# One-hot masks of the first graph layer stored and loaded back in the second; layer norm's small operations for two tiles at once

## The chip, the cores and the metric

The kernel runs on one core of a Trainium2 chip. The metric is the device time of the whole program in microseconds, taken as the median of several runs. The kernel before has a median of 3148.76 us over three runs (3148.06 to 3152.65).

## What is computed

Ten thousand rows of 512 numbers go through a layer norm, two graph attention layers of four heads with 256 columns each, and a last product back to 512 columns, which is added to the input. Then a second layer norm feeds a mixture of eight experts, whose gates go through eight Sinkhorn steps.

```python
def gat_conv(x, src, dst, W, att_src, att_dst, bias):
    h = (x @ W).reshape(N, HEADS, HID)
    a_src = jnp.sum(h * att_src, axis=-1)
    a_dst = jnp.sum(h * att_dst, axis=-1)
    e = jax.nn.leaky_relu(a_src[src] + a_dst[dst], NEG_SLOPE)
    m = jax.ops.segment_max(e, dst, num_segments=N)
    e = jnp.exp(e - m[dst])
    s = jax.ops.segment_sum(e, dst, num_segments=N)
    alpha = e / (s[dst] + 1e-16)
    msg = alpha[:, :, None] * h[src]
    out = jax.ops.segment_sum(msg, dst, num_segments=N)
    return out.reshape(N, HEADS * HID) + bias

h = jax.nn.relu(gat_conv(_layernorm(x), src, dst, W1, ..., b1))
h = jax.nn.relu(gat_conv(h, src, dst, W2, ..., b2))
x = x + (h @ fcW + fcb)
x = x + ffn(_layernorm(x))          # Sinkhorn gates, top 1250 rows of each expert, 8 products 512 x 512
```

The edges are the same in both graph layers. `_layernorm` takes mean and variance of a row with an epsilon of 1e-5.

## The kernel before

The 10000 nodes are 79 tiles of 128 (the last has 16 rows). A first stage makes `h` of the first graph layer for every tile. `gat_layer(0)` and `gat_layer(1)` then go over the 79 tiles. In each of them every engine runs its own loop over steps `i`, with the order written out by hand, and semaphores hold the loops together.

Edges are sorted by target node, so a tile's edges are a short list: up to 128 in a first list and up to 32 in a second. GpSimd gathers the rows of the source nodes by index (L844): attention terms up to 14 tiles ahead (`att_of`), the rows of `h` four tiles ahead (`rows_of`). SyncE loads the tile's own rows (`own_rows`, L677), in the second layer also rows of `x` (L685), and stores results (`store`).

Per tile, VectorE makes two masks (`masks`, L1852 and L1853): `hot`, 128 x 128, compares each edge's target with the column number; `hot_q`, 128 x 256, does it for the second list. TensorE takes the masks as weights: `own_sums` (L1335, L1336) for the share of the node itself, `sums` (L1315 to L1317) for the sum of messages per node. ScalarE scales the gathered rows (`messages`, L1038, L1041) and rounds them into `msg_hi` (L1045); VectorE makes the remainder `msg_lo` (`low_messages`, L1861, L1864). VectorE's `gather` (L1884) adds the own rows; TensorE transposes them (`turn`, L1302); ScalarE and VectorE split the result into `act_hi` (`high`, L1055) and `act_lo` (`low`, L1896); TensorE multiplies by the weights (`product`, L1275 to L1277 in the first layer, three parts; L1286 to L1291 in the second, two parts).

Softmax weights are found for a batch of tiles at a time, eight in all late batches (`BATCHES`): `pack_terms`, `shift_terms`, `find_shares` and `keep_shares` stand at the end of four consecutive VectorE steps, with transposes on TensorE and an `Exp` on ScalarE between them.

In the second layer the layer norm follows the product. For the tile before (`i - 1`) VectorE's step holds `residual` (L1922), `spread_of` (`bn_stats` L1926, `bn_aggr` L1928, epsilon L1930) and, near its end, `scale_of` (`scales`, L1933 to L1939, four operations on one column with a drain between them). The power -0.5 in between is made by GpSimd (`power`, L875), which places it among its gathers. ScalarE applies scale and bias (`normalised`, L1066); SyncE then stores the tile to `out` and `xn_rows` (L696, L697). The result lies in one of four buffers, `result_of(t)`.

The order in the second layer, step `i`: TensorE does `product(i, 0)`, `turn(i + 1)`, `own_sums(i + 2)`, transposes of a batch, `product(i, 1)`, `sums(i + 2)`. VectorE does `residual(i - 1, 1)`, `gather(i + 1)`, `spread_of(i - 1)`, `residual(i, 0)`, `low_messages(i + 2)`, `low(i + 1)`, `own_shares(i + 2)`, `scale_of(i - 1)`, `masks(i + 3)`, stages of a batch. ScalarE does `messages(i + 2)`, `high(i + 1)`, the `Exp` of a batch, `normalised(i - 1)`. SyncE does `x_rows(i + 1)`, `own_rows(i + 3)`, `store(i - 1)`.

Afterwards the routing (Sinkhorn steps, ranks) and the experts run; the change does not touch them.

Of the kernel before, what the change touches and what calls it, by code (L numbers as in the profile page):

```python
# [13 lines left out]
P = 128  # L14
N = 10000
E = 20000
D = 512
# [87 lines left out]
def gnn_ffn_kernel(nc, x, src, dst, W1, att_src1, att_dst1, b1, W2, att_src2, att_dst2, b2, fcW, fcb,  # L105
                   gate_w, experts, out):
    ctx = ExitStack()
    with ctx:
# [13 lines left out]
        att_rows = [dram(f"att_rows{n}", (NPAD, ATT)) for n in (1, 2)]  # L122

# [175 lines left out]
        hot = sbg("hot", [P, 2, P], F32R)  # L299
        hot_q = sbg("hot_q", [P, 2, 2, P], F32R)  # L300
# [40 lines left out]
        ln2 = sbg("ln2", [P, 16])  # L341
        m_diag = own[:, 1, 0:HEADS * P].rearrange("p (h e) -> p h e", h=HEADS)
        m_seen = x_plus[:, 1, :].rearrange("p (h e) -> p h e", h=HEADS)
        half_neg = sbg("half_neg", [P, 1])
# [19 lines left out]
        own_summed = sem("own_summed")  # L364
        gathered_ready = sem("gathered_ready")
# [171 lines left out]

        def folded(c):

            return bank(3 * ((c + 1) % 2) if c < KH else 0)[:, FOLDED + c // 2 * EXPERTS:FOLDED + (c // 2 + 1) * EXPERTS]  # L540
# [55 lines left out]
        def _(sp):  # L596
# [73 lines left out]
            def gat_layer(n):  # L670
# [7 lines left out]

                def x_rows(t):
# [7 lines left out]
                def store(t):  # L687
# [59 lines left out]
                if n == 0:  # L747
                    for m in range(2):
                        sp.wait_ge(stored[m], 16 * ((NT + 1 - m) // 2))
                else:  # L750
# [23 lines left out]
        def _(pool):  # L774
# [67 lines left out]
            def gat_layer(n):  # L842
# [28 lines left out]
                def power(t):  # L871
                    if not 0 <= t < NT or n == 0:
                        return
                    pool.wait_ge(var_ready, t + 1)
                    pool.tensor_tensor(ln2[:, 9:10], ln2[:, 8:9], half_neg[:], ALU.pow).then_inc(pow_ready, 1)  # L875

                def overfull_tile(t, rows, count, before_it, nth):
# [14 lines left out]
                    if n == 1:  # L892
                        pool.wait_ge(m_var, own_nth + 1)
                        pool.sem_inc(passed, 1)
                        pool.tensor_tensor(ln2[:, 9:10], ln2[:, 8:9], half_neg[:], ALU.pow).then_inc(m_pow, 1)
# [79 lines left out]
        def _(act):  # L975
# [52 lines left out]
            def gat_layer(n):  # L1028
# [120 lines left out]
        def _(pe):  # L1149
# [110 lines left out]
            def gat_layer(n):  # L1260
# [44 lines left out]
                def sums(t):  # L1305
# [7 lines left out]
                    for half in range(2):  # L1313
                        cols = slice(half * 512, half * 512 + 512)
                        pe.matmul(sums_of(half), hot[:, g % 2, :], msg_hi[:, cols], start=True, stop=False)  # L1315
                        pe.matmul(sums_of(half), hot[:, g % 2, :], msg_lo[:, cols], start=False, stop=False)  # L1316
                        mm = pe.matmul(sums_of(half), hot_q[:, g % 2, half, :], msgq[:], start=False, stop=True)  # L1317
                    mm.then_inc(sums_done, 1)

                def own_sums(t):  # L1320
# [5 lines left out]
                    pe.wait_ge(alpha_ready, nth_batch(n, b) + 1)  # L1326
                    if n == 0:
# [7 lines left out]
                    pe.matmul(shares, hot[:, g % 2, :], beta_t[:, s, 0, j, :, :].rearrange("p v h -> p (v h)"), start=True, stop=False)  # L1335
                    pe.matmul(shares, hot_q[:, g % 2, 0, :], beta_t[:, s, 1, j, :, :].rearrange("p v h -> p (v h)"), start=False, stop=False)  # L1336
# [170 lines left out]
        def _(dve):  # L1507
# [239 lines left out]
            def gat_layer(n):  # L1747
# [553 lines left out]
```

## Time and profile before

| | us |
|---|---|
| median of three runs | 3148.76 |
| the profiled execution | 3153.27 |
| its span, first to last instruction | 3151.5 |
| TensorE matmul busy | 2741.9 (87%) |
| TensorE weight loads busy | 2595.5 (82%) |
| VectorE busy | 2241.9 (71%) |
| GpSimd busy | 1478.6 (47%) |
| ScalarE busy | 1119.6 (36%) |

The profile is one execution. Busy times are sums over the whole span, which has stages with different limits: the making of `h` (0 to about 600 us), the first graph layer (to about 1750), the second (to about 2645), routing (to about 2850) and the experts. A share over the whole span is therefore a mean over unlike stages, and the reading has to go by stage: the table of windows, the waits in a window, and the instructions in order of time. PE is TensorE's matmuls, PEld its weight loads, DVE VectorE, ACT ScalarE, POOL GpSimd, SP SyncE; a "q" behind an engine is its sequencer. PEclk is the mean granted clock of TensorE, 1.00 being 2.4 GHz and 0.50 being 1.2 GHz.

### The profile page before, as it was taken

How to read it: one execution, taken by the hardware profiler on the slowest of the kernel's cores; microseconds unless marked ns; L12 is line 12 of the kernel's file. 1: busy time of each engine (PE TensorE's matmuls, PEld its weight loads, DVE VectorE, ACT ScalarE, POOL GpSimd, SP SyncE). 2: the span in 40 equal slices, each digit the busy share in tenths (PEclk: the TensorE clock that was granted, in tenths of full speed). 3: DMA queues.
4: the chain of work that ended last, by engine and by line, in shares of the span. 5: the costliest groups of instructions: out<-in, count | busy, mean ns of one | idle time of the engine just before them, and what ended most of it. 6: DMA issues, size and time to landing. Idle time of an engine off the chain costs nothing.

```text
span 3151.5 us, 52415 instructions
## 1 busy us (share of the span) xinstructions
PE 2741.9 (87%) x18191; PEld 2595.5 (82%) x18193; DVE 2241.9 (71%) x5798; ACT 1119.6 (36%) x2044; POOL 1478.6 (47%) x1473
## 2 busy tenths in 40 slices
PE   8999999489999999999999458998999995118998
PEld 8999999389999999999999457888888885117776
DVE  6887785567766666666665458888888885886662
ACT  2222222233333333333332134555555553102332
POOL 6760122674343444444210565666766621006776
PEclk9999999699999999999999678999999997559999
DMA  3343453234344343434442235566655655006887
GB/s 112 122 136 130 136 155 121 79 110 110 106 125 117 111 121 105 121 105 118 115 116 81 70 107 156 177 187 190 189 182 185 187 184 178 0 0 126 140 140 130
DMA packets 219825, 400.30 MB, mean 127 GB/s; under 512 B 95782, under 2 KB 96054, under 8 KB 219552
## 3 DMA queue, kind: packets, MB, share of 16 engines
q1 hardware_dynamic: 139152, 261.57, 26.1%
q0 software_dynamic: 80400, 135.28, 19.6%
q8 instruction: 149, 2.44, 0.3%
q14 instruction: 124, 1.02, 0.1%
HBM read 290.33 MB, written 145.82 MB: 138 GB/s over the span
## 4 chain that ended last, share of the span: by engine, by line
PE 55%; DVE 19%; issue 7%; POOL 7%; DVEq 6%; DMA 3%; ACT 2%; POOLq 1%; ACTq 0%; SPq 0%
PE ps L1275 10%; PE ps L1277 9%; PE ps L1276 9%; PE ps L1238 3%; PE ps L1240 3%; PE ps L1239 3%; PE ps L1302 3%; DVE act_lo L1896 2%; DVE gathered L1884 2%; POOL src_att L844 2%; POOL dst_att L844 2%; POOL out_dram L966 2%; DVE msg_lo L1861 1%; DVEq L1865 1%; PE ps L1316 1%
## 5 line engine op out<-in xcount | busy, mean ns | idle before, releaser
L1275 PE MATMUL ps<-w_hi,act_hi 128*128 128x344 f32 x1896 | 620.3, 327 | 0.0
L1277 PE MATMUL ps<-w_hi,act_lo 128*128 128x344 f32 x1896 | 606.0, 320 | 0.0
L1276 PE MATMUL ps<-w_lo,act_hi 128*128 128x344 f32 x1896 | 605.5, 319 | 0.0
L844 POOL DMA_INDIRECT near_h<-h_rows,src_ok x158 | 162.8, 1030 | 564.9 <-DVEq L1865 525.5
L844 POOL DMA_INDIRECT src_att<-att_rows,src_ok x316 | 308.2, 975 | 166.7 <-issue 95.6
L844 POOL DMA_INDIRECT dst_att<-att_rows,dst_ok x316 | 344.4, 1090 | 88.5 <-issue 88.5
L1289 PE MATMUL ps<-fc_hi,act_hi 128*128 128x256 f32 (+1 forms) x1264 | 368.7, 292 | 0.0
L1290 PE MATMUL ps<-fc_lo,act_hi 128*128 128x256 f32 (+1 forms) x1264 | 368.0, 291 | 0.0
L1291 PE MATMUL ps<-fc_hi,act_lo 128*128 128x256 f32 (+1 forms) x1264 | 366.4, 290 | 0.0
L1055 ACT ACTIVATE act_hi<-ps 128x1024 fp32r<-128x1024 f32 x158 | 161.2, 1021 | 576.6 <-PE ps L1302 569.9
L1275 PEld LDWEIGHTS ps<-w_hi,act_hi 128*128 128x128 f32 x1896 | 357.8, 189 | 1.5
L1276 PEld LDWEIGHTS ps<-w_lo,act_hi 128*128 128x128 f32 x1896 | 357.1, 188 | 0.0
L1277 PEld LDWEIGHTS ps<-w_hi,act_lo 128*128 128x128 f32 x1896 | 357.0, 188 | 0.0
L1238 PE MATMUL ps<-w_hi,xT_hi 128*128 128x344 f32 (+1 forms) x948 | 311.5, 329 | 0.8 <-DVEq L1556 0.8
L1239 PE MATMUL ps<-w_lo,xT_hi 128*128 128x344 f32 (+1 forms) x948 | 305.9, 323 | 0.0
L1240 PE MATMUL ps<-w_hi,xT_lo 128*128 128x344 f32 (+1 forms) x948 | 305.9, 323 | 0.0
L1038 ACT ACTIVATE near_h<-near_h,alpha_t 128x256 f32<-128x256 f32 x632 | 268.1, 496 | 81.0 <-DVEq L1844 40.6
L1896 DVE SCALAR_TENSOR_TENSOR act_lo<-ps,act_hi 128x1024 fp32r<-128x1024 f32 x158 | 193.5, 1225 | 119.4 <-ACT act_hi L1055 109.8
L1884 DVE SCALAR_TENSOR_TENSOR gathered<-own,own_share,ps 128x256 f32<-128x256 f32 x632 | 261.6, 476 | 22.2 <-PE ps L1317 6.5
L1289 PEld LDWEIGHTS ps<-fc_hi,act_hi 128*128 128x128 f32 x1264 | 251.5, 199 | 3.2
L1290 PEld LDWEIGHTS ps<-fc_lo,act_hi 128*128 128x128 f32 x1264 | 250.2, 198 | 0.0
L1291 PEld LDWEIGHTS ps<-fc_hi,act_lo 128*128 128x128 f32 x1264 | 249.6, 197 | 0.0
(392 smaller groups left out, 6201.0 us busy)
## 6 DMA issues: line engine op xcount, KB each, us to landing
own<-h_rows SPq DMA_DIRECT2D x158, 512.0 KB
h_rows<-h_out SPq DMA_DIRECT2D x79, 512.0 KB, 3.0
h_rows<-result SPq DMA_DIRECT2D x79, 512.0 KB
x_in<-in_x_dram SPq DMA_DIRECT2D x78, 256.0 KB
x_plus<-in_x_dram SPq DMA_DIRECT2D x78, 256.0 KB
out_dram<-result SPq DMA_DIRECT2D x40, 256.0 KB, 2.7
xn_rows<-result SPq DMA_DIRECT2D x40, 256.0 KB, 4.1
out_dram<-bias_row SPq DMA_DIRECT2D x38, 256.0 KB, 3.9
```

The lines of the kernel that those rows point to most:

```text
L844: pool.indirect_dma_start(out=to, out_offset=None, in_=rows_of, in_offset=bass.IndirectOffsetOnAxis(ap=index, axis=0), bounds_check=end, o ...
L1038: act.activation(near_h[:, g % 2, c], near_h[:, g % 2, c], ACT.Copy, scale=alpha_t[:, s, j * HEADS + m:j * HEADS + m + 1])
L1238: pe.matmul(cols, xT_hi[:, t.s, a], w1_hi[:, k, w], start=(k == 0), stop=False)
L1239: pe.matmul(cols, xT_hi[:, t.s, a], w1_lo[:, k, w], start=False, stop=False)
L1240: mm = pe.matmul(cols, xT_lo[:, t.s, a], w1_hi[:, k, w], start=False, stop=(k == KD - 1))
L1275: pe.matmul(cols, act_hi[:, g % 2, a], w2_hi[:, k, w], start=(k == 0), stop=False)
L1276: pe.matmul(cols, act_hi[:, g % 2, a], w2_lo[:, k, w], start=False, stop=False)
L1277: mm = pe.matmul(cols, act_lo[:, g % 2, a], w2_hi[:, k, w], start=False, stop=(k == KH - 1))
L1289: pe.matmul(cols, act_hi[:, g % 2, a], fc_hi[:, k, w], start=False, stop=False)
L1290: pe.matmul(cols, act_hi[:, g % 2, a], fc_lo[:, k, w], start=False, stop=False)
L1291: mm = pe.matmul(cols, act_lo[:, g % 2, a], fc_hi[:, k, w], start=False, stop=(k == KH - 1))
L1884: dve.scalar_tensor_tensor(gathered[:, c], own[:, g % 2, c], own_share[:, m:m + 1], head_sums(m), ALU.mult, ALU.add)
```

## The change

`hot` and `hot_q` become two views of one buffer `hots_of`, 128 x 384 for each of two slots. In the first layer VectorE makes the masks as before and SyncE stores each tile's 192 KB to a new tensor in device memory, `hot_rows`. In the second layer VectorE makes none: SyncE loads the tile's masks from `hot_rows`, after `sums` of two tiles before, and TensorE waits for the load before `own_sums`. In the first layer VectorE waits, before it writes a slot, for `own_sums` and `sums` of two tiles before and for the slot's store.

The layer norm's small operations (epsilon, power, `scales`) run once for two tiles, when the second of the pair is finished (`closes`; the last tile is alone), on two columns. `bn_stats` and `bn_aggr` stay per tile. `normalised` then does both tiles, and SyncE stores both, four stores in a row. `scales` computes the same Newton step with other operations, still four.

```diff
+        hot_rows = dram("hot_rows", (NT, P, 3 * P))
...
-        hot = sbg("hot", [P, 2, P], F32R)
-        hot_q = sbg("hot_q", [P, 2, 2, P], F32R)
+        hots_of = sbg("hots_of", [P, 2, 3 * P], F32R)
+        hot = hots_of[:, :, 0:P]
+        hot_q = hots_of[:, :, P:3 * P].rearrange("p s (h n) -> p s h n", h=2)
...
+        def closes(t):
+
+            return 0 <= t < NT and (t % 2 == 1 or t == NT - 1)
...
+                def masks(t):
+
+                    if not 0 <= t < NT:
+                        return
+                    if n == 0:
+                        sp.wait_ge(masks_made, t + 1)
+                        sp.dma_start(hot_rows[t], hots_of[:, t % 2, :].bitcast(F32)).then_inc(masks_stored[t % 2], 16)
+                    else:
+                        if t >= 2:
+                            sp.wait_ge(sums_done, NT + t - 1)
+                        sp.dma_start(hots_of[:, t % 2, :].bitcast(F32), hot_rows[t]).then_inc(masks_got[t % 2], 16)
+
...
-                    else:
-                        sp.wait_ge(xn2_ready, t + 1)
-                        rows = P if t < NT - 1 else LAST
-                        sp.dma_start(out[t * P:t * P + rows, :], result_of(t)[0:rows, 0:D]).then_inc(out_stored[t % 4], 16)
-                        sp.dma_start(xn_rows[t * P:t * P + rows, :], result_of(t)[0:rows, D:2 * D]).then_inc(out_stored[t % 4], 16)
+                    elif closes(t):
+                        for u in range(t - t % 2, t + 1):
+                            sp.wait_ge(xn2_ready, u + 1)
+                            rows = P if u < NT - 1 else LAST
+                            sp.dma_start(out[u * P:u * P + rows, :], result_of(u)[0:rows, 0:D]).then_inc(out_stored[u % 4], 16)
+                            sp.dma_start(xn_rows[u * P:u * P + rows, :], result_of(u)[0:rows, D:2 * D]).then_inc(out_stored[u % 4], 16)
...
                 for t in range(2):
                     own_rows(t)
+                    if n == 1:
+                        masks(t)
                 for i in range(-2, NT + 2):
                     x_rows(i + 1)
+                    if n == 0:
+                        masks(i + 2)
+                    elif i >= -1:
+                        masks(i + 3)
                     if i >= -1:
                         own_rows(i + 3)
                     store(i - 1)
...
                 def power(t):
-                    if not 0 <= t < NT or n == 0:
+
+                    if not closes(t) or n == 0:
                         return
-                    pool.wait_ge(var_ready, t + 1)
-                    pool.tensor_tensor(ln2[:, 9:10], ln2[:, 8:9], half_neg[:], ALU.pow).then_inc(pow_ready, 1)
+                    m = t % 2 + 1
+                    pool.wait_ge(var_ready, t // 2 + 1)
+                    pool.tensor_tensor(ln_pow[:, 0:m, 1], ln_pow[:, 0:m, 0], half_neg[:, 0:m], ALU.pow).then_inc(pow_ready, 1)
...
-                def normalised(t):
-                    if not 0 <= t < NT or n == 0:
+                def normalised(last):
+                    if not closes(last) or n == 0:
                         return
-                    act.wait_ge(scale_ready, t + 1)
-                    act.activation(result_of(t)[:, D:2 * D], result_of(t)[:, 0:D], ACT.Identity, bias=ln_scale[:, t, 1:2], scale=ln_scale[:, t, 0:1]).then_inc(xn2_ready, 1)
+                    act.wait_ge(scale_ready, last // 2 + 1)
+                    for t in range(last - last % 2, last + 1):
+                        act.activation(result_of(t)[:, D:2 * D], result_of(t)[:, 0:D], ACT.Identity, bias=ln_scale[:, t, 1:2], scale=ln_scale[:, t, 0:1]).then_inc(xn2_ready, 1)
...
                     pe.wait_ge(alpha_ready, nth_batch(n, b) + 1)
+                    if n == 1:
+                        pe.wait_ge(masks_got[t % 2], 16 * (t // 2 + 1))
...
                 def masks(t):
-                    if not 0 <= t < NT:
+                    if not 0 <= t < NT or n == 1:
                         return
-                    g = nth_tile(n, t)
-                    if g >= 2:
-                        dve.wait_ge(sums_done, g - 1)
-                    dve.tensor_scalar(hot[:, g % 2, :], iota[:], at_tile[:, 0, t:t + 1], None, ALU.is_equal)
-                    dve.tensor_scalar(hot_q[:, g % 2, :, :].rearrange("p h n -> p (h n)"), iota_wide[:], at_wide[:, t:t + 1], None, ALU.is_equal)
+                    if t >= 2:
+                        dve.wait_ge(own_summed, t - 1)
+                        dve.wait_ge(sums_done, t - 1)
+                        dve.wait_ge(masks_stored[t % 2], 16 * (t // 2))
+                    dve.tensor_scalar(hot[:, t % 2, :], iota[:], at_tile[:, 0, t:t + 1], None, ALU.is_equal)
+                    dve.tensor_scalar(hot_q[:, t % 2, :, :].rearrange("p h n -> p (h n)"), iota_wide[:], at_wide[:, t:t + 1], None, ALU.is_equal).then_inc(masks_made, 1)
...
+                def variance(rows, s):
+                    dve.drain()
+                    dve.bn_stats(ln_sum[:], rows)
+                    dve.drain()
+                    dve.bn_aggr(ln_mean[:, s, :], ln_sum[:])
+
+                def spread(m, ready):
+                    dve.drain()
+                    dve.tensor_scalar(ln_pow[:, 0:m, 0], ln_mean[:, 0:m, 1], EPS_LN, None, ALU.add).then_inc(ready, 1)
+
+                def scales(to, m, ready):
+
+                    var, y, step = ln_pow[:, 0:m, 0], ln_pow[:, 0:m, 1], ln_try[:, 0:m]
+                    dve.scalar_tensor_tensor(step, var, -0.5, y, ALU.mult, ALU.mult)
+                    dve.drain()
+                    dve.tensor_tensor(step, step, y, ALU.mult)
+                    dve.drain()
+                    dve.scalar_tensor_tensor(to[:, :, 0], step, 1.5, y, ALU.add, ALU.mult)
+                    dve.drain()
+                    dve.scalar_tensor_tensor(to[:, :, 1], ln_mean[:, 0:m, 0], -1.0, to[:, :, 0], ALU.mult, ALU.mult).then_inc(ready, 1)
...
                 def spread_of(t):
                     if not 0 <= t < NT or n == 0:
                         return
-                    variance(result_of(t)[:, 0:D], var_ready)
+                    variance(result_of(t)[:, 0:D], t % 2)
+                    if closes(t):
+                        spread(t % 2 + 1, var_ready)
 
                 def scale_of(t):
-                    if not 0 <= t < NT or n == 0:
+                    if not closes(t) or n == 0:
                         return
-                    dve.wait_ge(pow_ready, t + 1)
-                    scales(ln_scale[:, t, :], scale_ready)
+                    dve.wait_ge(pow_ready, t // 2 + 1)
+                    scales(ln_scale[:, t - t % 2:t + 1, :], t % 2 + 1, scale_ready)
```

## Rows read from the trace of the kernel before

**Rows 1.** Busy time by stage: window; PE, PEld, DVE, ACT, POOL busy (instructions); PEclk, DMA share, GB/s.
```profile
650.00:1740.00 1090.00, 1090.00 (x6955) 1057.24 (x6956) 714.07 (x1546) 382.81 (x687) 414.90 (x415) 1.00 0.41 112
...
2100.00:2560.00 460.00, 426.60 (x3169) 405.71 (x3167) 407.07 (x1099) 265.25 (x463) 300.88 (x301) 0.96 0.60 188
```

**Rows 2.** Waits, 2000 to 2560 us: who waited for whom, total us, times, longest.
```profile
PEld ps L1302 <- DVEq L1889: 49.5, 24, 4.5
PE ps L1302 <- DVEq L1889: 44.6, 24, 4.3
...
DVE msg_lo L1861 <- ACT msg_hi L1045: 3.9, 7, 0.7
```

**Rows 3.** Timeline of VectorE, an ordinary step: start us, us, instruction, idle before.
```profile
2263.15 0.69 DVE L1926 BATCH_NORM_STATS2 ln<-bias_row 128x6 f32<-128x512 f32 x1 [0.18 <-issue]
...
2264.18 0.15 DVE L1930 TENSOR_SCALAR ln<-ln 128x1 f32<-128x1 f32 x1
...
2267.91 0.21 DVE L1933 SCALAR_TENSOR_TENSOR ln<-ln 128x1 f32<-128x1 f32 x1
...
2268.75 0.28 DVE L1852 TENSOR_SCALAR hot<-iota,at_tile 128x128 fp32r<-128x128 f32 x1
...
2269.38 0.15 DVE L1921 TENSOR_TENSOR att<-ps,gate_base 128x8 f32<-128x8 f32 x1
...
2271.78 0.69 DVE L1926 BATCH_NORM_STATS2 ln<-result 128x6 f32<-128x512 f32 x1 [0.18 <-issue]
```

**Rows 4.** Timeline of VectorE: `bn_stats` starts around one batch of eight tiles.
```profile
2217.81 0.69 DVE L1926 BATCH_NORM_STATS2 ln<-bias_row 128x6 f32<-128x512 f32 x1 [0.18 <-issue]
...
2227.73 0.69 DVE L1926 BATCH_NORM_STATS2 ln<-result 128x6 f32<-128x512 f32 x1 [0.18 <-issue]
...
2240.27 0.69 DVE L1926 BATCH_NORM_STATS2 ln<-result 128x6 f32<-128x512 f32 x1 [0.54 <-issue]
...
2253.47 0.69 DVE L1926 BATCH_NORM_STATS2 ln<-bias_row 128x6 f32<-128x512 f32 x1 [0.18 <-issue]
```

**Rows 5.** Timelines of TensorE (`turn` after gaps) and VectorE (another batch's `keep` step).
```profile
2172.25 1.97 PE L1302 MATMUL ps<-ident,gathered 128*128 128x128 f32 x8 [4.33 <-DVEq L1889]
...
2239.88 1.97 PE L1302 MATMUL ps<-ident,gathered 128*128 128x128 f32 x8 [2.32 <-DVEq L1889]
...
2253.44 1.09 PE L1302 MATMUL ps<-ident,gathered 128*128 128x128 f32 x8 [1.48 <-DVEq L1889]
...
2172.28 0.69 DVE L1926 BATCH_NORM_STATS2 ln<-bias_row 128x6 f32<-128x512 f32 x1 [0.18 <-issue]
...
2183.20 0.69 DVE L1926 BATCH_NORM_STATS2 ln<-bias_row 128x6 f32<-128x512 f32 x1 [0.18 <-issue]
```

**Rows 6.** Timelines of VectorE and GpSimd at the second layer's start.
```profile
1836.83 0.22 DVE L1933 SCALAR_TENSOR_TENSOR ln<-ln 128x1 f32<-128x1 f32 x1 [7.05 <-POOL ln L875]
...
1860.79 0.22 DVE L1933 SCALAR_TENSOR_TENSOR ln<-ln 128x1 f32<-128x1 f32 x1 [4.59 <-POOL ln L875]
...
1845.08 1.01 POOL L844 DMA_INDIRECT src_att<-att_rows,src_ok  x1 [3.16 <-DVEq L1776]
...
1860.16 0.59 POOL L875 TENSOR_TENSOR ln<-ln,half_neg 128x1 f32<-128x1 f32 x1
```

**Rows 7.** Timeline of all engines, 2200 to 2224 us: an ordinary step.
```profile
2206.23 0.81 ACT L1066 ACTIVATE result<-result,ln_scale 128x512 f32<-128x512 f32 x1 [2.87 <-DVE ln_scale L1939]
...
2207.93 0.50 SPq L685 DMA_DIRECT2D x_plus<-in_x_dram  x1
...
2209.51 1.06 ACT L1045 ACTIVATE msg_hi<-near_h 128x1024 fp32r<-128x1024 f32 x1
...
2210.50 0.19 PEld L1335 LDWEIGHTS ps<-beta_t,hot 128*128 128x128 f32 x1
...
2210.65 1.24 DVE L1861 TENSOR_TENSOR msg_lo<-near_h,msg_hi 128x1024 fp32r<-128x1024 f32 x1
```

**Rows 8.** DMA issues of 2000 to 2560 and 800 to 1600 us: KB each, us to landing.
```profile
xn_rows<-bias_row SPq DMA_DIRECT2D x28, 256.0 KB, 4.9
...
att_rows<-att SPq DMA_DIRECT2D x2, 103.5 KB, 10.2
```

More of the change, by code:

```diff
@@ L364, in gnn_ffn_kernel @@
         own_summed = sem("own_summed")
+        masks_made = sem("masks_made")
+        masks_stored = [sem("masks_stored0"), sem("masks_stored1")]
+        masks_got = [sem("masks_got0"), sem("masks_got1")]
         gathered_ready = sem("gathered_ready")
@@ L1314, in sums @@
                         cols = slice(half * 512, half * 512 + 512)
-                        pe.matmul(sums_of(half), hot[:, g % 2, :], msg_hi[:, cols], start=True, stop=False)
-                        pe.matmul(sums_of(half), hot[:, g % 2, :], msg_lo[:, cols], start=False, stop=False)
-                        mm = pe.matmul(sums_of(half), hot_q[:, g % 2, half, :], msgq[:], start=False, stop=True)
+                        pe.matmul(sums_of(half), hot[:, t % 2, :], msg_hi[:, cols], start=True, stop=False)
+                        pe.matmul(sums_of(half), hot[:, t % 2, :], msg_lo[:, cols], start=False, stop=False)
+                        mm = pe.matmul(sums_of(half), hot_q[:, t % 2, half, :], msgq[:], start=False, stop=True)
                     mm.then_inc(sums_done, 1)
@@ L1334, in own_sums @@
                     shares = by_node(n, t)
-                    pe.matmul(shares, hot[:, g % 2, :], beta_t[:, s, 0, j, :, :].rearrange("p v h -> p (v h)"), start=True, stop=False)
-                    pe.matmul(shares, hot_q[:, g % 2, 0, :], beta_t[:, s, 1, j, :, :].rearrange("p v h -> p (v h)"), start=False, stop=False)
+                    pe.matmul(shares, hot[:, t % 2, :], beta_t[:, s, 0, j, :, :].rearrange("p v h -> p (v h)"), start=True, stop=False)
+                    pe.matmul(shares, hot_q[:, t % 2, 0, :], beta_t[:, s, 1, j, :, :].rearrange("p v h -> p (v h)"), start=False, stop=False)
                     pe.matmul(shares, one_rows[:], one_zero[:].rearrange("p v h -> p (v h)"), start=False, stop=True).then_inc(own_summed, 1)
@@ L1922, in residual @@
                     dve.tensor_tensor(result_of(t)[:, c], bank(q % 3)[:, 0:D // 2], x_plus[:, t % 2, c], ALU.add).then_inc(copied, 1)
-                def variance(rows, ready):
+                def variance(rows, s):
                     dve.drain()
-                    dve.bn_stats(ln2[:, 0:6], rows)
+                    dve.bn_stats(ln_sum[:], rows)
                     dve.drain()
-                    dve.bn_aggr(ln2[:, 6:8], ln2[:, 0:6])
+                    dve.bn_aggr(ln_mean[:, s, :], ln_sum[:])
+                def spread(m, ready):
                     dve.drain()
-                    dve.tensor_scalar(ln2[:, 8:9], ln2[:, 7:8], EPS_LN, None, ALU.add).then_inc(ready, 1)
-                def scales(to, ready):
-                    dve.scalar_tensor_tensor(ln2[:, 10:11], ln2[:, 9:10], ln2[:, 8:9], ln2[:, 9:10], ALU.mult, ALU.mult)
+                    dve.tensor_scalar(ln_pow[:, 0:m, 0], ln_mean[:, 0:m, 1], EPS_LN, None, ALU.add).then_inc(ready, 1)
+                def scales(to, m, ready):
+                    var, y, step = ln_pow[:, 0:m, 0], ln_pow[:, 0:m, 1], ln_try[:, 0:m]
+                    dve.scalar_tensor_tensor(step, var, -0.5, y, ALU.mult, ALU.mult)
                     dve.drain()
-                    dve.tensor_scalar(ln2[:, 10:11], ln2[:, 10:11], -0.5, 1.5, ALU.mult, ALU.add)
+                    dve.tensor_tensor(step, step, y, ALU.mult)
                     dve.drain()
-                    dve.tensor_tensor(to[:, 0:1], ln2[:, 9:10], ln2[:, 10:11], ALU.mult)
+                    dve.scalar_tensor_tensor(to[:, :, 0], step, 1.5, y, ALU.add, ALU.mult)
                     dve.drain()
-                    dve.scalar_tensor_tensor(to[:, 1:2], ln2[:, 6:7], -1.0, to[:, 0:1], ALU.mult, ALU.mult).then_inc(ready, 1)
+                    dve.scalar_tensor_tensor(to[:, :, 1], ln_mean[:, 0:m, 0], -1.0, to[:, :, 0], ALU.mult, ALU.mult).then_inc(ready, 1)
                 def spread_of(t):
@@ L2028, in overfull_tile @@
                                           gate_base[:, bass.ds(t, 1), :].rearrange("p o a -> p (o a)"), ALU.add).then_inc(m_gated, 1)
-                        variance(result[:, 0, 0:D], m_var)
+                        variance(result[:, 0, 0:D], 0)
+                        spread(1, m_var)
                         dve.wait_ge(m_pow, own_nth + 1)
-                        scales(ln_scale[:, bass.ds(t, 1), :].rearrange("p o a -> p (o a)"), m_scale)
+                        scales(ln_scale[:, bass.ds(t, 1), :], 1, m_scale)
                 def gate_bases():
```

10 lines of the change are left out of this document (7 added, 3 removed).

## The prediction

> **What bounds the kernel now.** I read the table of stages first. In the first graph layer TensorE is busy in every microsecond of the stretch and its granted clock is 1.00 (2.4 GHz), while VectorE is busy 714 of 1090 us [rows 1]. Whatever VectorE saves or SyncE adds there lies beside matmuls. In the second layer TensorE is busy 426.6 of 460 us at a mean granted clock of 0.96, VectorE 407.1 of 460 [rows 1]: two engines close to full, and the shares alone do not say which one leads.
>
> The table of waits says it. In 560 us of the second layer TensorE and its weight loads stand for 44.6 and 49.5 us (the same gaps, seen from both) before `turn`, L1302, for VectorE's end of `gather`; VectorE waits for ScalarE's `msg_hi` 3.9 us in all [rows 2]. VectorE sets the pace wherever there is a gap.
>
> Where the gaps lie is read from VectorE's timeline, from one `bn_stats` (L1926, one in every step of the loop) to the next. An ordinary step is 2263.15 to 2271.78, 8.63 us [rows 3]. TensorE has no gap in it, so there both engines need 8.6 us. Around each batch of eight tiles four steps are longer, since VectorE does `pack_terms`, `shift_terms`, `find_shares` and `keep_shares` at their ends: 9.92, 12.54, 13.20 and 9.68 us from the starts in [rows 4] and the 2263.15 of [rows 3], together 45.3. The seven batches that start at tiles 26 to 74 take 45.3 to 47.0, mean 46.1, by the same reading. That is 11.6 us over four ordinary steps. The sixteen steps between 1881.77 and 2055.02, the smaller batches, are 35.2 us over sixteen ordinary ones, like three more late batches: ten in all.
>
> **What each part costs.** *Masks off VectorE in layer 2.* From the start of L1852 (2268.75) to that of the instruction behind L1853 (2269.38) are 0.63 us [rows 3]; they leave every step. In layer 1 both stay.
>
> *Layer norm for two tiles.* The four operations of `scales` run from 2267.91 to 2268.75, 0.84 us; the addition of epsilon (L1930) takes 0.15 and a drain of about 0.07 goes with it [rows 3]. In the new code the step whose finished tile has an even number has none of this; the step of an odd tile keeps all of it on two columns. No row shows a two-column form. The nearest are L1930 with one column, 0.15, and L1921 with eight, 0.15 [rows 3], so I take the same time for it. `bn_stats` and `bn_aggr` stay per tile. Thus a step saves 1.69 us behind an even tile and 0.63 behind an odd one, 1.16 in the mean.
>
> *What becomes of it.* In ordinary steps nothing: TensorE's own 8.6 us remain. In a late batch `pack` and `find` follow odd tiles, `shift` and `keep` even ones. From the seven means: pack 10.1 - 0.63 = 9.5; shift 12.2 - 1.69 = 10.5; find 13.5 - 0.63 = 12.9. `keep` is the doubtful one. After a gap of 4.33 us the turn of [rows 5] runs at half speed, 1.97 us for eight transposes against 1.09 after a gap of 1.48, and that batch's `keep` step, 2172.28 to 2183.20, is 10.9 us with TensorE never idle in it: TensorE at 1.2 GHz is then the late one. Today four of the seven drop to the low clock already in the shift step (a gap of 2.32, then 1.97 us), where VectorE's lateness covers it. With the shift step 1.7 us shorter its gap shrinks below 1.48; the gap of the find step stays near 12.9 - 8.6 = 4.3. So I expect the low clock to move to `keep`, where it shows: 10.9 us. Sum 9.5 + 10.5 + 12.9 + 10.9 = 43.8, a saving of 2.3 a batch; with full clock in `keep` (8.6) it is 4.6. Eight of ten batches by the first, two by the second: 8 x 2.3 + 2 x 4.6 = 27.6 us.
>
> *The ramp.* At the layer's start VectorE stands 7.05 and 4.59 us in `scales` for GpSimd's power, which queues behind index gathers [rows 6]. The first wait goes (tile 0 closes no pair). The second does not: GpSimd reaches the power of the pair (0, 1) after the same gathers, earlier by one power (0.6) and by its own 3.16 us wait for packed terms, which now come sooner. So 1860.79 becomes about 1857.0: 3.8 us. Later the power takes half the places in GpSimd's queue, for two columns; GpSimd is ahead there.
>
> *SyncE, layer 1.* A 192 KB store each tile, issued when the masks are made. The wait put in front of it ends at the end of one VectorE step; the load of `own` queued behind it already waits for the next step's `gather`, so nothing is held longer. VectorE's new wait for the store two tiles back has two tiles' time, some 28 us, against the slowest store of comparable size, 10.2 us [rows 8]. Cost 0; without that cover the price would be the excess of a landing over 28 us.
>
> *SyncE, layer 2.* Mask load, `x` load, `own` load, and behind odd tiles four stores at once. The closing store waits for two `normalised` instead of one (0.81 us more, [rows 7]), then issues two stores more (0.8): the `x` load of 2207.93 moves to about 2209.5, the mask load behind it to 2210.0. TensorE's new wait sits before `own_sums`, L1335, of the next step, 2210.50 + 8.6 = 2219.1 [rows 7], and `product`'s second half and `sums` queue behind it. Lead 9.1 us. No row shows a 192 KB load landing; stores of 256 KB take 4.9 in this stretch, the slowest rows 10.2 [rows 8]. I take 4.9, being nearest in shape: no cost. At 10.2 it is 1.1 us per pair. Steps behind even tiles have no store and more lead. Masks add about a tenth to the layer's 188 GB/s; gathers and `own` are issued over a step ahead of use.
>
> *ScalarE.* `messages` queues behind two `normalised` in closing steps. Today `msg_hi` ends at 2210.57 and `msg_lo` starts at 2210.65 [rows 7], a slack of 0.1. With 0.81 us more on ScalarE and 0.63 less on VectorE, VectorE waits: about a microsecond in ordinary steps, where it now has 1.16 to spare, 0.4 in the step behind `pack`, none behind `find`. The shift step loses its `normalised`, and with it a wait of like size. Net 0, at worst 0.4 x 10 = 4 us.
>
> One rule speaks against the whole. By busy time TensorE leads in the second layer, 426.6 us to 407.1 [rows 1]. The Trainium skill, "Perfetto Trace Analysis", section "Identifying the Most-Contended Engine", says to optimise the engine of highest occupancy first, and to judge TensorE by its weight loads' busy share rather than by matmuls. By the first half VectorE's saving would be worth nothing here (the second rival below); by the second half, weight loads busy 405.7 us, the two tie, and the waits decide.
>
> Sum: 27.6 + 3.8 = 31 us. The profiled execution took 3153.27 us (span 3151.5 and 1.8 around it), 4.5 above the median of three, 3148.76. It becomes 3122, and the median 3148.76 - 31 = 3118.
>
> **Rivals.** *VectorE's whole saving arrives* (79 x 1.16 = 92 us less the unused parts, 56 to 90): for it, VectorE waits for almost nothing today; against it, ordinary steps have no gap on TensorE, which caps them at 8.6. It would need the clock to stay at 2.4 GHz throughout. Time about 3075.
>
> *TensorE is the bound everywhere, or the new waits eat the saving*: gaps before `turn` only turn into low-clock stretches or into waits for ScalarE. For it: 93% busy, and the slack of 0.1 at `msg_hi`; against it: 45 us of waiting in 560. From no change to 15 us, about 3144.
>
> *Mask loads come late*, slower than before: TensorE stands at `own_sums` in one step of every pair. It costs 39 x (landing - 9.1); it overtakes the 31 us at a landing of 9.9 and the measurable bound at 10.1. At 11 us: 39 x 1.9 - 31 = 43 us slower, 3192. For it: SyncE issues in order, and four stores stand ahead of the load; against it, landings of 4.9.
>
> *The change does not do what it says*: the masks stay on VectorE in layer 2. The code's first line returns for that layer, so this has no more than 1%.
>
> **How the numbers follow.** The forecast has 0.71, with a range of its own from 18 us (2.3 less the 0.4 at ScalarE, ten times, ramp nothing) to 52 (4.6 ten times, the ramp 6), so 3097 to 3131. The whole saving has 0.08; the TensorE bound 0.13, 0.08 of it within 0.2%; late masks 0.07; no effect 0.01. This kernel's time can be told apart to about 0.2%, 6.3 us: faster 0.71 + 0.08 + 0.05 = 0.84, same 0.09, slower 0.07. The range from 3089 to 3141 leaves out the tail of either side (gains over 60 or under 8 us): most of the first rival, half of the second and the third.
>
> **What would show it.** Right: in layer 2 no L1852 or L1853; ordinary steps still 8.6 us; the four batch steps near 9.5, 10.5, 12.9 and 10.9; TensorE's wait before L1302 in 560 us falls from 45 to about 30; a first `scales` without a wait and a second near 1857; layer 1 unchanged within a microsecond. Wrong: TensorE idle before `own_sums` (mask loads), VectorE idle before `msg_lo` for much over a microsecond in batch steps (ScalarE), ordinary steps under 8.5 us, or TensorE gaps in layer 1.

## The result and the profile after

The changed kernel takes 3116.03 us (median of four runs, 3114.82 to 3116.99), the kernel before 3148.49 beside it. The ratio is 0.9893, 95% interval 0.9881 to 0.9905: 32 us by the medians, 1.1% faster. The forecast was 3118, 31 us faster.

| | before | after |
|---|---|---|
| profiled execution, us | 3153.27 | 3116.13 |
| its span | 3151.5 | 3114.2 |
| start of the second layer (first `bn_stats`) | 1816.31 | 1814.68 |
| second layer, first `bn_stats` to last | 823.67 | 793.16 |
| from there to the end | 511.5 | 506.4 |

The second layer became 30.5 us shorter. The other 6.8 us of the two spans lie where the change does nothing, or almost nothing (below, under what was not expected).

Busy time by stage in the changed kernel, columns as in [rows 1]:

```profile
650.00:1740.00 1090.00, 1090.00 (x6956) 1057.24 (x6956) 713.49 (x1544) 382.80 (x687) 413.57 (x414) 1.00 0.44 125
2100.00:2560.00 460.00, 436.35 (x3229) 415.73 (x3228) 375.75 (x927) 270.47 (x473) 276.42 (x276) 0.96 0.67 212
```

The first layer is as it was: TensorE busy throughout at full clock, while the stores of the masks raise the transfers from 112 to 125 GB/s. In the second, VectorE fell from 407.1 to 375.8 us of 460 and TensorE rose from 426.6 to 436.4, for more steps fit in.

The waits of the changed kernel from 2000 to 2560 us (who waited for whom, total us, times, longest):

```profile
PEld ps L1337 <- DVEq L1927: 35.2, 22, 3.6
PE ps L1337 <- DVEq L1927: 30.6, 18, 3.4
DVE gathered L1922 <- PE ps L1352: 30.0, 35, 1.2
DVE att L1959 <- PE ps L1326: 16.7, 9, 2.6
DVE msg_lo L1899 <- ACT msg_hi L1079: 10.0, 13, 0.8
```

L1337 is `turn`, L1302 before: TensorE's wait there fell from 44.6 to 30.6 us [rows 2]. Two waits of VectorE for TensorE (`sums`, L1352, and `product`, L1326) took its place. In the kernel before they were, in the same stretch:

```profile
DVE gathered L1884 <- PE ps L1317: 2.6, 5, 1.1
DVE att L1921 <- PE ps L1291: 0.2, 1, 0.2
```

VectorE now waits 30.0 us for `sums` before `gather`, 1.2 at most each time, and 16.7 for `product`. So TensorE sets the pace in more of the steps than before. No row of this window has TensorE waiting for masks.

The steps around one batch of eight tiles, before and then after, cut at the starts of `bn_stats` (before: those of [rows 4], up to the 2263.15 of [rows 3]); columns as in [rows 1], in the order `pack`, `shift`, `find`, `keep`, and for after the ordinary step behind them:

```profile
2217.81:2227.73 9.92, 9.29 (x74) 8.82 (x72) 8.84 (x28) 6.92 (x12) 7.92 (x8) 1.00 0.66 211
2227.73:2240.27 12.54, 10.22 (x75) 9.28 (x76) 10.83 (x29) 4.52 (x10) 8.01 (x8) 0.97 0.52 176
2240.27:2253.47 13.20, 11.72 (x70) 10.97 (x68) 11.60 (x29) 8.01 (x14) 7.50 (x7) 0.77 0.54 167
2253.47:2263.15 9.68, 9.20 (x72) 8.68 (x72) 8.69 (x27) 4.32 (x8) 6.70 (x7) 1.00 0.45 129
```

```profile
2198.88:2208.43 9.55, 9.11 (x73) 8.64 (x71) 8.48 (x25) 4.91 (x9) 6.88 (x8) 1.00 0.54 155
2208.43:2219.00 10.57, 9.88 (x74) 8.93 (x74) 9.51 (x23) 5.02 (x11) 6.58 (x7) 1.00 0.75 253
2219.00:2231.15 12.15, 9.16 (x70) 8.54 (x70) 10.86 (x28) 8.36 (x14) 8.55 (x9) 1.00 0.63 198
2231.15:2242.43 11.28, 11.28 (x65) 10.90 (x66) 7.32 (x20) 5.11 (x9) 4.50 (x5) 0.70 0.57 174
2242.43:2251.02 8.59, 8.59 (x69) 8.33 (x68) 7.18 (x18) 3.95 (x7) 5.90 (x6) 1.00 0.39 94
```

These nine lines show the case. The first three steps lost 0.4, 2.0 and 1.0 us. Before, TensorE's low clock (0.77) fell into `find`, where VectorE was late anyway and TensorE still stood 1.5 us. After, it falls into `keep` (0.70), where TensorE is busy 11.28 of 11.28 us and VectorE 7.32: the step grew by 1.6. The ordinary step is TensorE's own, 8.59 of 8.59 at full clock.

The shown batch is one of four of the seven late ones whose clock fell, before, at the end of `shift` or the start of `find` (in two of them once more in `keep`). In the other three it fell into `keep` already (10.76, 10.92 and 11.16 us); first one of these, then the mildest `keep` of the changed kernel:

```profile
2172.28:2183.20 10.92, 10.92 (x65) 10.55 (x66) 8.69 (x28) 5.16 (x9) 7.08 (x7) 0.73 0.52 153
```

```profile
2387.74:2397.49 9.75, 9.75 (x65) 9.38 (x66) 7.33 (x20) 5.12 (x9) 4.50 (x5) 0.82 0.66 211
```

So on the mean of the seven `keep` grew by 0.8 us, from 10.28 to 11.07, and not by 1.6.

The turns behind the three gaps of this batch, ending `pack`, `shift` and `find`:

```profile
2208.40 1.09 PE L1337 MATMUL ps<-ident,gathered 128*128 128x128 f32 x8 [0.45 <-DVEq L1927]
2218.96 1.09 PE L1337 MATMUL ps<-ident,gathered 128*128 128x128 f32 x8 [0.69 <-DVEq L1927]
2231.11 1.23 PE L1337 MATMUL ps<-ident,gathered 128*128 128x128 f32 x8 [2.99 <-DVEq L1927]
```

The gap at the end of `shift` was 2.32 us [rows 5] and is 0.69; the one at the end of `find` grew from 1.48 to 2.99, since TensorE is no longer late when it comes to it. Behind that gap the clock falls.

### The profile page after: what moved, and what is told of

It is laid out like the page before. It is cut to its first block, busy times and chain, and to the rows that moved or that the text cites. A ratio compares the mean times of both kernels' runs of the same rounds, so it can differ in the third digit from the quotient of the medians.

```text
span 3114.2 us, 52107 instructions
## 1 busy us (share of the span) xinstructions
PE 2737.7 (88%) x18192; PEld 2592.8 (83%) x18193; DVE 2170.6 (70%) x5445; ACT 1116.9 (36%) x2044; POOL 1440.1 (46%) x1434
## 4 chain that ended last, share of the span: by engine, by line
PE 63%; DVE 16%; issue 6%; POOL 6%; DVEq 5%; DMA 2%; ACT 1%; POOLq 1%; SPq 0%; ACTq 0%
PE ps L1310 10%; PE ps L1312 9%; PE ps L1311 9%; PE ps L1337 4%; PE ps L1273 3%; PE ps L1275 3%; PE ps L1274 3%; PE ps L1324 3%; PE ps L1325 3%; PE ps L1326 3%; PE ps L1351 2%; PE ps L1352 2%; PE ps L1350 2%; POOL dst_att L876 2%; POOL src_att L876 2%
## 5 line engine op out<-in xcount | busy, mean ns | idle before, releaser
L876 POOL DMA_INDIRECT dst_att<-att_rows,dst_ok x316 | 334.5, 1059 | 92.5 <-issue 92.5
L1326 PE MATMUL ps<-fc_hi,act_lo 128*128 128x256 f32 (+1 forms) x1264 | 366.2, 290 | 0.0
L1326 PEld LDWEIGHTS ps<-fc_hi,act_lo 128*128 128x128 f32 x1264 | 249.0, 197 | 0.0
```

The source lines that it names most:

```text
L876: pool.indirect_dma_start(out=to, out_offset=None, in_=rows_of, in_offset=bass.IndirectOffsetOnAxis(ap=index, axis=0), bounds_check=end, o ...
L1326: mm = pe.matmul(cols, act_lo[:, g % 2, a], fc_hi[:, k, w], start=False, stop=(k == KH - 1))
```

## The experiments

Ratios are to the kernel before, measured beside each run. The layer's length is that of the table above, of the profiled execution; the columns on the right are means of the seven late batches and of the ordinary steps among them. The kernel before had medians from 3144.05 to 3148.49 us beside these runs, so two kernels are compared by their ratios or by the layer, not by the first column. Code cuts show the lines of an edit that matter.

| kernel | time, us | ratio, 95% interval | layer 2 | pack | shift | find | keep | ordinary |
|---|---|---|---|---|---|---|---|---|
| before | 3148.49 | 1 | 823.67 | 10.09 | 12.24 | 13.51 | 10.28 | 8.65 |
| after | 3116.03 | 0.9893 (0.9881 to 0.9905) | 793.16 | 9.57 | 10.57 | 12.16 | 11.07 | 8.63 |
| masks alone | 3126.45 | 0.9941 (0.9924 to 0.9957) | 800.65 | 9.67 | 11.44 | 12.82 | 9.92 | 8.54 |
| norm alone | 3133.15 | 0.9961 (0.9947 to 0.9975) | 809.45 | 10.09 | 10.86 | 12.85 | 11.35 | 8.59 |
| gaps filled | 3090.51 | 0.9825 (0.9808 to 0.9841) | 766.38 | 9.57 | 10.57 | 12.16 | 8.28 | 8.63 |
| gathers capped | 3104.53 | 0.9869 (0.9853 to 0.9886) | 780.54 | 9.56 | 10.58 | 12.16 | 10.85 | 8.63 |
| both of these | 3085.94 | 0.9802 (0.9788 to 0.9815) | 755.54 | 9.56 | 10.59 | 12.16 | 8.28 | 8.63 |
| filled without a gap | 3129.34 | 0.9945 (0.9930 to 0.9960) | 801.20 | 9.57 | 10.57 | 12.16 | 10.56 | 9.16 |
| masks as idle work | 3118.47 | 0.9916 (0.9901 to 0.9932) | 791.34 | 9.52 | 10.57 | 12.42 | 10.85 | 8.59 |
| ScalarE in shift | 3124.09 | 0.9937 (0.9916 to 0.9958) | 800.64 | 9.57 | 10.57 | 12.87 | 11.17 | 8.63 |
| masks late | 3290.97 | 1.0457 (1.0438 to 1.0476) | 968.74 | 9.57 | 16.11 | 12.11 | 12.77 | 8.6 or 15.4 |

**Masks alone.** The changed kernel with layer norm tile by tile again.

```diff
-            return 0 <= t < NT and (t % 2 == 1 or t == NT - 1)
+            return 0 <= t < NT
```

> The masks are stored and loaded back, the layer norm's small operations stay per tile (every tile closes). My theory (VectorE's batch steps shorten, TensorE's 8.6 us cap the ordinary ones, the low clock decides the keep step): 0.63 us off pack, shift and find of ten batches, 1.9 us each, and keep unchanged or up to 1 us longer where the low clock moves into it; nothing from the ramp, since the power keeps its place. 10 to 19 us faster than before, about 3134. Rival (every microsecond taken from VectorE counts alike): 0.63 of 1.16, so 54 per cent of 32.5, 17.6 us, and the ordinary steps get shorter too.

**Norm alone.** The changed kernel without store and loads of the masks, which VectorE makes in both layers.

```diff
-                    if not 0 <= t < NT or n == 1:
+                    if not 0 <= t < NT:
```

> The layer norm's small operations for two tiles, the masks made by VectorE in both layers as before. My theory: 1.06 us off shift (ten batches), little off keep (TensorE is late there), nothing off pack and find, plus the ramp's 4 to 6 us: 13 to 18 us faster, about 3133; ordinary steps stay at 8.6. Rival (the saving counts alike wherever it falls): 46 per cent of 32.5, 15 us, without a change in the ramp.

Masks alone took 23.0 us off the second layer, the pairing alone 14.2: together 37.2, where both at once gave 30.5. So each part works by itself, and 7 us of the second are lost when the first is there. By the ratios they are 19 and 12 us, where 10 to 19 and 13 to 18 were expected. These sums do not tell the theory from its rival (18 and 15 us); the ordinary steps do, which lose 0.11 us at most. In the late batches the pairing on top of the masks is worth only 43.85 - 43.37 = 0.5 us each: `shift` and `find` give 1.5, and `keep` takes 1.15 back. Forecast for a batch were 43.8.

**Gaps filled.** The changed kernel with nine idle matmuls of 512 columns on TensorE ahead of `turn` in the last step of every batch but the first two, that is in the 3 us gap.

```diff
                     if n == 0:
                         product(i, 1)
+                    if n == 1 and i >= 0 and any(stage == 3 for _, stage in batches_at(i)):
+                        for _ in range(9):
+                            pe.matmul(bank(4), one_rows[:], fc_hi[:, 0, 0:512], start=True, stop=True)
                     turn(i + 1)
```

> The changed kernel, and in the ten or so steps of the second layer that follow find_shares TensorE does nine matmuls of 512 columns into an unused bank while it waits for gather. They change no result. My theory (the keep step is 11.3 us because TensorE runs at 1.2 GHz after a gap of 3.0 us): the gap shrinks to about 0.9, the clock stays at 2.4 GHz, keep falls to about 9, 2.3 us in each of ten batches: 20 us faster than the changed kernel, about 3096. Rival (keep is long for another reason, ScalarE's messages or the transposes of the shares): no change, or 1 to 2 us a batch slower from the matmuls themselves.

The `find` and the `keep` step of the same batch in this kernel (columns as above), and TensorE at the start of the latter:

```profile
2202.57:2214.73 12.16, 11.28 (x79) 10.10 (x79) 10.88 (x28) 8.37 (x14) 8.56 (x9) 1.00 0.62 194
2214.73:2223.03 8.30, 8.30 (x65) 7.97 (x66) 7.32 (x21) 3.52 (x7) 4.14 (x5) 1.00 0.63 193
```

```profile
2211.54 2.27 PE L1449 MATMUL ps<-fc_hi,one_rows 128*128 128x512 f32 x9
2214.69 1.09 PE L1337 MATMUL ps<-ident,gathered 128*128 128x128 f32 x8 [0.88 <-DVEq L1930]
```

More work on TensorE made the kernel 0.0068 of 3148, 21 us, faster (the layer 26.8). `find` kept its 12.16 us, since the matmuls lie inside the gap (0.88 us of it are left); `keep` fell from 11.28 to 8.30 at a clock of 1.00. The same number of matmuls (65) is done in either `keep`. So the low clock there is worth 2.8 us a batch, from 11.07 to 8.28 in the mean of the late ones.

**Filled without a gap.** The same nine matmuls three steps later, in ordinary steps.

```diff
+                    if n == 1 and any(stage == 3 for _, stage in batches_at(i - 3)):
```

> The changed kernel with the same nine idle matmuls in as many steps, but three steps after the last step of a batch, where TensorE has no gap. Theory (ordinary steps are TensorE's own time, and the filling paid only because it stood in a gap): each costs its own length, 9 x 0.22 = 2.0 us, in 13 or 14 steps, less in the few early ones where TensorE waits: 16 to 28 us slower than the changed kernel, 3132 to 3144; the ordinary steps that hold them go from 8.6 to about 10.6 us. Rival (VectorE or ScalarE sets the ordinary step, TensorE has slack in it): under 8 us, or faster if more activity by itself keeps the clock up.

One such step, columns as above:

```profile
2259.21:2269.94 10.73, 10.73 (x78) 10.00 (x78) 7.26 (x19) 4.64 (x9) 8.19 (x9) 1.00 0.59 186
```

An ordinary step went from 8.6 to 10.7: the 2.1 us of the matmuls in full. So TensorE sets it, and it is the place of the filling that pays, not its amount. Over the whole kernel that cost 0.0052 of 3148, 16 us, the lower end of the 16 to 28 expected; the second layer grew by 8.0 alone: eight such late steps cost 17, the early batches, which have gaps there, gave back 5, and three late `keep` steps that ran at 9.8 instead of 11.3 about another 4. Why these three did so is open.

**Masks as idle work.** Two operations of the shapes of the removed ones, into buffers that nobody reads, in the steps without a batch stage.

```diff
+                    if n == 1 and 0 <= i and i + 3 < NT and not batches_at(i):
+                        dve.tensor_scalar(m_hot[:], iota[:], at_tile[:, 0, i:i + 1], None, ALU.is_equal)
+                        dve.tensor_scalar(iota_wide[:].bitcast(F32R), fc_hi[:, 0, 0:2 * P].bitcast(F32), at_wide[:, i:i + 1], None, ALU.is_equal)
```

> The changed kernel with VectorE's two mask operations put back as idle work of the same shapes, into buffers that nothing reads, in the steps of the second layer that hold no batch work only (about 32 of 78). Theory (TensorE sets the ordinary step at 8.6 us, VectorE has a microsecond to spare in it, so what the change took out of VectorE there was worth nothing): 0 to 4 us slower than the changed kernel, about 3117, ordinary steps still 8.6. Rival (VectorE sets the ordinary step too): 0.63 x 32 = 20 us slower, 3136, ordinary steps 9.2 us.

VectorE in this kernel (start us, us, instruction, idle before): the added pair, and the `bn_stats` of its step and of the next two.

```profile
2180.61 0.69 DVE L1964 BATCH_NORM_STATS2 ln_sum<-result 128x6 f32<-128x512 f32 x1 [0.18 <-issue]
...
2186.15 0.28 DVE L2103 TENSOR_SCALAR m_hot<-iota,at_tile 128x128 f32<-128x128 f32 x1
2186.34 0.58 DVE L2104 TENSOR_SCALAR iota_wide<-fc_hi,at_wide 128x256 fp32r<-128x256 f32 x1
2186.84 0.15 DVE L1959 TENSOR_TENSOR att<-ps,gate_base 128x8 f32<-128x8 f32 x1
...
2189.26 0.69 DVE L1964 BATCH_NORM_STATS2 ln_sum<-bias_row 128x6 f32<-128x512 f32 x1 [0.18 <-issue]
...
2197.79 0.69 DVE L1964 BATCH_NORM_STATS2 ln_sum<-bias_row 128x6 f32<-128x512 f32 x1 [0.18 <-issue]
```

With 0.7 us more VectorE work (2186.15 to 2186.84) two ordinary steps take 8.65 and 8.53; the layer is 1.8 us shorter, not 20 longer. By the ratios the kernel is 0.0023, 7 us, slower, where 0 to 4 were expected; the two intervals overlap. In ordinary steps the removal bought nothing. Why `find` takes 0.26 us more here, is open.

**ScalarE in shift.** One idle copy of 128x512 between the exponentials of a batch and the messages, where the kernel before had a `normalised`.

```diff
+                    if n == 1 and any(stage == 1 for _, stage in batches_at(t - 3)):
+                        act.activation(near_q[:, g % 2, :], near_q[:, g % 2, :], ACT.Copy)
+                        act.drain()
```

> The changed kernel with one idle ScalarE copy of 128x512 put between the exponentials of a batch and the messages behind them, where the kernel before had a normalised (0.8 us) and the pairing took it away. Theory (the find step fell to 12.16 and not to the 12.9 forecast, because the messages start 0.8 us sooner once that normalised is gone): the find step goes back up by 0.6 to 0.8 us, to 12.8 to 12.9, the shift step stays at 10.6, and the whole is 4 to 8 us slower than the changed kernel, ratio to the kernel before about 0.991. Rival (the find step fell for another reason, such as less work on VectorE in it): find stays at 12.2, the whole within 2 us of the changed kernel.

ScalarE from the exponentials of one batch to its messages and VectorE's `msg_lo` behind them: first the changed kernel, then this one, then masks alone, where that `normalised` (L1101) still stands.

```profile
2216.51 0.47 ACT L1094 ACTIVATE expo<-expo 32x320 f32<-32x320 f32 x1 [5.48 <-DVEq L1837]
2216.88 1.69 ACT L1072 ACTIVATE near_h<-near_h,alpha_t 128x256 f32<-128x256 f32 x4
...
2220.53 1.23 DVE L1899 TENSOR_TENSOR msg_lo<-near_h,msg_hi 128x1024 fp32r<-128x1024 f32 x1
```

```profile
2217.59 0.47 ACT L1097 ACTIVATE expo<-expo 32x320 f32<-32x320 f32 x1 [5.48 <-DVEq L1840]
2217.97 0.61 ACT L1071 ACTIVATE near_q<-near_q 128x512 f32<-128x512 f32 x1
2218.65 1.71 ACT L1075 ACTIVATE near_h<-near_h,alpha_t 128x256 f32<-128x256 f32 x4
...
2222.32 1.23 DVE L1902 TENSOR_TENSOR msg_lo<-near_h,msg_hi 128x1024 fp32r<-128x1024 f32 x1 [0.65 <-ACT msg_hi L1082]
```

```profile
2219.27 0.47 ACT L1094 ACTIVATE expo<-expo 32x320 f32<-32x320 f32 x1 [6.73 <-DVEq L1837]
2219.64 0.80 ACT L1101 ACTIVATE result<-result,ln_scale 128x512 f32<-128x512 f32 x1
2220.35 0.89 ACT L1072 ACTIVATE near_h<-near_h,alpha_t 128x256 f32<-128x256 f32 x2
```

From the exponentials to the messages are 0.37, 1.06 and 1.08 us. With the copy VectorE waits 0.65 us for `msg_hi`, and `find` is 12.87: what was expected, and what masks alone has (12.82). The whole came out further up than the 4 to 8 us expected, 0.0044 of 3148, 14 us, by the ratios; the layer, 7.5 longer, lies within it.

**Gathers capped.** The changed kernel with GpSimd's lists of gathers at the start of the second layer cut, so that the power of the first pair of tiles does not queue behind them.

```diff
-                    upto = min(i + 14, 3 * i + 12) + 1
+                    upto = min(i + 14, 3 * i + 12, i + 14 if n == 0 else i + 12 + max(0, (i - 1) // 4)) + 1
```

> The changed kernel, and in the second layer GpSimd gathers attention terms 12 tiles ahead at first instead of 14, so that the first pair's power no longer queues behind two more tiles of gathers. My theory (the ramp is set by VectorE standing 11 us in scales for that power): the wait falls to about 1 us and the layer's steps come 7 to 10 us earlier, 3107. Rival (the ramp is set by the gathers themselves, which all have to be issued): the wait goes elsewhere and the time stays within 2 us of 3116.

The power of the first pair and VectorE's `scales` behind it in the changed kernel, then the power in this one:

```profile
1855.32 0.76 POOL L909 TENSOR_TENSOR ln_pow<-ln_pow,half_neg 128x2 f32<-128x2 f32 x1
1856.12 0.16 DVE L1975 SCALAR_TENSOR_TENSOR ln_try<-ln_pow 128x2 f32<-128x2 f32 x1 [11.04 <-POOL ln_pow L909]
```

```profile
1845.07 0.76 POOL L909 TENSOR_TENSOR ln_pow<-ln_pow,half_neg 128x2 f32<-128x2 f32 x1
```

The 11.0 us wait was GpSimd's queue; the second step went from 22.45 us to 12.21, and the layer is 12.6 shorter (0.0024 of 3148, 8 us, by the ratios). Of the rest, 1.5 us come from one more late `keep` that ran at 9.8 instead of 11.3.

**Both of these.** The last edit and the filled gaps together.

> The changed kernel with both earlier edits: nine idle matmuls ahead of turn in the last step of each batch, and GpSimd's list of gathers capped at the start of the second layer. They act on different stretches (the batch steps from tile 3 on, and the first two steps), so by the theory their gains add: 21 + 7 = 28 us below the changed kernel, about 3083 (3079 to 3087), ratio to the kernel before 0.980. Rival (the earlier start only lets one of the later gaps grow, or the capped list makes gathers late where the clock stays full): no more than the better of the two, about 3091.

The ratios put it 0.0091 of 3148, 29 us, below the changed kernel, with the two gains of 21 and 8 added, as expected. Its late stretch, columns as above:

```profile
2100.00:2560.00 460.00, 448.85 (x3416) 424.83 (x3415) 389.17 (x956) 281.01 (x491) 268.15 (x267) 1.00 0.68 216
```

The clock is 1.00 where it was 0.96. This is the fastest of all, 62 us below the kernel before.

**Masks late.** The changed kernel with the mask loads one step later in SyncE's queue.

```diff
-                    elif i >= -1:
-                        masks(i + 3)
+                    elif i >= 0:
+                        masks(i + 2)
```

> The changed kernel with the mask loads of the second layer one step later in SyncE's queue, so that the load stands about 0.3 us (steps with stores) or 3.6 us (steps without) ahead of the own_sums that needs it, where it had 8.6 us more. Theory (masks come in time because of that lead, a load takes 2 to 5 us to land): TensorE now stands before own_sums in nearly every step with stores, 38 steps by 1.7 to 4.6 us, so 65 to 175 us slower than the changed kernel, 3180 to 3290, with idle time of TensorE put down to the masks. Rival (TensorE has room for it, or loads land in well under a microsecond): within 10 us of the changed kernel, about 3116 to 3126.

Its waits from 2000 to 2560 us, the landing of the load (KB, us), its late stretch, and one load (SyncE) with the first use of its masks:

```profile
PE ps L1372 <- issue: 86.0, 23, 5.0
```

```profile
hots_of<-hot_rows SPq DMA_DIRECT2D x79, 192.0 KB, 4.7
```

```profile
2100.00:2560.00 460.00, 377.65 (x2569) 357.19 (x2567) 298.18 (x727) 217.01 (x380) 242.88 (x242) 0.86 0.53 166
```

```profile
2286.04 0.61 SPq L701 DMA_DIRECT2D hots_of<-hot_rows  x1
...
2291.64 0.29 PEld L1372 LDWEIGHTS ps<-beta_t,hots_of 128*128 128x128 f32 x1 [5.04 <-issue]
```

TensorE stands before `own_sums` (L1372) in every step with stores, 86.0 / 23 = 3.7 us each, and the late `shift` and ordinary steps among these take 14.5 to 16.9 us: the standing, and a low clock beside it (0.86 in the mean of the stretch). The layer is 176 us longer, 4.5 for each of 39 pairs, just above the 65 to 175 expected. The load lands in 4.7 us, so the one step more of lead that it has in the changed kernel is what makes it free.

## Why the prediction was right

The forecast of the layer was 27.6 + 3.8 = 31.4 us; it lost 30.5. By its own steps:

- *Ordinary steps gain nothing*: shown, 8.65 to 8.63. Idle masks there cost nothing, idle matmuls their whole length. Some 32 of the layer's steps are of this kind.
- *The four steps of a late batch*, forecast 9.5, 10.5, 12.9 and 10.9, came as 9.57, 10.57, 12.16 and 11.07; sum 43.8 forecast, 43.4 found.
- *`find`* was the one mis-sized term: 12.9 against 12.16. The step on ScalarE had named the `normalised` that leaves the shift step, and set its "wait of like size" against losses elsewhere, net 0. But those losses did not come (`shift` is 10.57, not 10.9), and the gain was 0.7 us a batch; the copy put back in its place restores 12.87. The gain in seven late batches, 7 x 0.7 = 5 us, is close to the 7.5 us that the copy costs the layer.
- *The low clock moves from shift, where it is covered, into keep*: shown by the clocks of the nine lines (0.97 and 0.77 before, 0.70 in `keep` after) and by the filled gaps. "Eight of ten batches" at the low clock was too few: in the late seven all but one `keep` take 11.3, that one 9.75, none 8.6. The gap of `find` came out at 3.0, not 4.3, and the clock fell all the same. The 4.3 had taken TensorE's share of this step for an ordinary one, 8.6; in the changed kernel it is 9.16, so that a `find` of 12.9 would have left 3.7. The four batches of before are read a little off too: in two of them the clock fell at the end of `shift`, in two at the start of `find`.
- *Early batches*: three late batches' worth, 8.3 us, were forecast; the sixteen steps went from 173.25 to 167.12, 6.1 us. With the gaps filled the three early `keep` steps fall to 8.27, 8.27 and 8.98, so there too the low clock holds the rest.
- *The ramp*: the second `scales` starts at 1856.12 against a forecast of 1857.0 and 1860.79 before [rows 6]. From the first to the fourth `bn_stats` 4.7 us were saved, forecast 3.8. The first tile's wait went, as forecast; the one left is 11.0 us long, and the capped gathers show that nearly all of it could go too.
- *SyncE, first layer, mask loads*: no cost, as forecast. The landing taken by analogy, 4.9 us, is 4.7 in the kernel with the masks late; the changed kernel's own rows give none. Its lead in an ordinary closing step is 8.8 us, from a load issued at 2252.30 to its use at 2261.12; the forecast was 9.1.
- *ScalarE's delay in ordinary steps*: VectorE waits 0.75 to 0.79 us for `msg_hi`, forecast about a microsecond, and it vanishes in the slack.

That the sum came out so close is partly luck. In the seven late batches `find` gave 5 us more than forecast, and `keep`, at the low clock in all of them, took 7 x (11.07 - 10.44) = 4.4 us back, 10.44 being the forecast's mix of 10.9 and 8.6. The low end of its range is also 1 us off: ten times 2.3 - 0.4 is 19, not 18.

The rivals: "TensorE is the bound everywhere" fell with the gain. The whole saving (3075) fell with the ordinary steps and `keep`. "Mask loads come late" was a matter of one place in a queue: with it taken away the kernel is 4.6% slower than before. Its price in the forecast, 39 x (landing - lead), gives 39 x (4.7 - 0.3) = 172 us with the lead of 0.3 that was expected of the late load, against 176 found. That agreement is luck: the run shows the sum to be made otherwise, of less standing (3.7) and the low clock beside it.

The rule of the Trainium skill, "Perfetto Trace Analysis", section "Identifying the Most-Contended Engine", by which the engine of highest occupancy is optimised first, would have set this change aside if taken alone. TensorE had the highest occupancy by its matmuls, 426.6 us to 407.1 [rows 1], and less work on VectorE took 30 us off the layer; the waits told it.

## What to carry to other kernels

With two engines near full, cut the time into steps, and ask in each which wait ends last: here the masks' 0.63 us brought 0.8 and 0.7 us in the steps `shift` and `find`, and 0.1 in ordinary ones. Where the granted clock falls at a stall, and the stall shrinks, ask which step the low clock will fall into next. A gap that cannot be closed can be filled with idle matmuls: within the gap nine of them gained 21 us here, outside it each set cost its 2.1 us. A moved load costs nothing only as long as its place in the queue gives it more lead than its landing, here 8.8 us to 4.7.

## What was not expected of the hardware

- **A gap costs more behind it than in it.** The 2.99 us gap of `find` costs nothing as such (VectorE is late), but 2.8 us in the step after it.
- **The length of a stall alone does not tell when the clock falls.** In the changed kernel the seven late gaps of `find` are 2.97 to 3.01 us long, and the turns behind them take from 1.09 us, full speed, to 1.97, half speed. Six of the `keep` steps behind them take 11.3 us at a mean clock of 0.70, one 9.75 at 0.82: there the low clock covers less of the step. Before, a turn behind a gap of 2.32 us already ran at half speed, 1.97 us [rows 5]. What decides is open.
- **Two columns cost as much as one here**: 0.15 to 0.18 us for each small operation of `scales` on two, against 0.15 to 0.16 on one (0.21 for the first, which is another operation).
- **Code that no edit touched varies.** From the layer's last `bn_stats` to the end took 506.4 to 513.8 us in the eleven profiled executions. The layer's own length is free of that, though it is one execution's: the combined kernel gained 37.6 us there and 29 by the ratios.
